# Cross-attention and MXFP8 feed-forward: the setup's work in another order, rope tables on GpSimd and ScalarE

## What was changed

ScalarE does its tile work of a slot ahead of the leading step instead of after it; SP issues its ring loads ahead of the leading step and one slot earlier. The rope tables are multiplied on GpSimd and scaled on ScalarE instead of on VectorE. The gate matrix is inverted in quarters, each right behind its scan, and its first four tiles are read from the scanned copy, so that the first ring load is dropped. The scans of ctx and w_out move back by one slot, those of up_w and down_w by three.

```diff
--- before
+++ after
...
-        SEEN_AT = (0, 6, 11)
-        TOP_AT = (0, 8, 13)
-        SCALE_AT = (0, 10, 15)
+        SEEN_AT = (0, 9, 14)
+        TOP_AT = (0, 11, 16)
+        SCALE_AT = (0, 13, 18)
         EXCHANGE = ((PG, PG + 1), (PC, PU + 1), (PD, PD + 1))
...
+
+        def ring_count(q):
+
+            return 16 * (q // 2 + q % 2)
...
                 sp.dma_start(dst[:], src).then_inc(consts_in, 16)
-            load_ring(0)
+            load_ring(1)
             early_steps(0, step)
+            load_ring(2)
             sp.dma_start(ctx_all.rearrange("p (b c) -> p b c", c=CK),
                          ctx_in.rearrange("b t c -> t b c")).then_inc(ctx_all_in, 16)
-            load_ring(1)
             sp.dma_start(scan_wo.rearrange(rows_of, k=512), w_out.rearrange(row_major, p=P)).then_inc(wo_in, 16)
             sp.dma_start(scan[1].rearrange(rows_of, k=512), up_w.rearrange(row_major, p=P)).then_inc(up_in, 16)
             sp.wait_ge(ctx_seen, 1)
             sp.dma_start(scan[2].rearrange("p (n k) -> p n k", k=I), down_w.rearrange(row_major, p=P)
                          ).then_inc(down_in, 16)
             for i in range(1, SLOTS):
-                early_steps(i, step)
-                q, odd = divmod(i + 4, 4)
-                if odd == 0 and 2 <= q < SLOTS // 4:
+                q, odd = divmod(i + 5, 4)
+                if odd == 0 and 3 <= q < SLOTS // 4:
                     if q - 2 == WO_AT // 4:
                         sp.wait_ge(w_t, 4 * q - 4)
                     else:
                         sp.wait_ge(w_y, rounded(4 * q - 4))
                     load_ring(q)
+                early_steps(i, step)
             sp.wait_ge(setup_done, 1)
...
                         if t == WO_AT:
-                            pe.wait_ge(ring_in[(t // 4) % 2], 16 * (t // 8 + 1))
+                            pe.wait_ge(ring_in[(t // 4) % 2], ring_count(t // 4))
                         src = ring[(t // 4) % 2][:, t % 4, :]
...
+            act.wait_ge(tab_ready, 1)
+            act.wait_ge(tab_fac, 1)
+            for table in (rope_c, rope_s):
+                for at, factor in ((slice(0, NH), FQ), (slice(NH, NQK), FK)):
+                    last = nc.scalar.activation(table[:, at, :], table[:, at, :], ACT.Copy, scale=factor)
+            last.then_inc(tab_done, 1)
+
             for i in range(SLOTS + 2):
                 if i == SCALE_AT[1] + 1:
                     act.wait_ge(fac_ready, 1)
-                early_steps(i, step)
                 if i < SLOTS and not is_wo(i):
...
                     nc.scalar.activation(dst(0), src, ACT.Identity, scale=scale).then_inc(w_hi, 1)
+                early_steps(i, step)
...
+            pool.wait_ge(norm_in, 32)
+            pool.wait_ge(angles_in, 32)
+            nc.gpsimd.tensor_tensor(rope_c[:], norm_b, cos_sb[:].unsqueeze(1).broadcast_to([P, NQK, HD]), ALU.mult)
+            nc.gpsimd.tensor_tensor(halves(rope_s[:]), rot(norm_b),
+                                    sin_sb[:].rearrange("p (o two e) -> p o two e", o=1, two=2)
+                                    .broadcast_to([P, NQK, 2, HD // 2]), ALU.mult).then_inc(tab_ready, 1)
+
             for i in range(-2, SLOTS + 1):
+                if i == 0:
+                    pool.wait_ge(tab_done, 1)
                 t = i + 2
                 if t < SLOTS and not is_wo(t):
                     w, n = matrix(t)
-                    if n == 0:
-                        pool.wait_ge(w_inv, w + 1)
-                    if t % 4 == 0:
-                        pool.wait_ge(ring_in[(t // 4) % 2], 16 * (t // 8 + 1))
+                    if w == 0 and n % 4 == 0:
+                        pool.wait_ge(w_inv, n // 4 + 1)
+                    if w > 0 and n == 0:
+                        pool.wait_ge(w_inv, w + 4)
+                    if t % 4 == 0 and t >= 4:
+                        pool.wait_ge(ring_in[(t // 4) % 2], ring_count(t // 4))
                     if rounded(t) >= 4:
                         pool.wait_ge(w_d, rounded(t) - 3)
-                    nc.gpsimd.tensor_tensor(blocks(wy[rounded(t) % 4]), blocks(ring[(t // 4) % 2][:, t % 4, :]),
+                    raw = ring[(t // 4) % 2][:, t % 4, :] if t >= 4 else scan[0][:, 512 * t:512 * t + 512]
+                    nc.gpsimd.tensor_tensor(blocks(wy[rounded(t) % 4]), blocks(raw),
                                             spread(wblk[w][:, 1, n * NB:(n + 1) * NB], NB), ALU.mult
...
-            def inverses(w):
+            def inverses(w, rows):
                 blk = wblk[w]
-                link(v.tensor_scalar(blk[:, 0, :], blk[:, 0, :], 1.0 / FP8_MAX, SCALE_FLOOR, ALU.mult, ALU.max))
-                link(v.reciprocal(blk[:, 1, :], blk[:, 0, :]))
+                link(v.tensor_scalar(blk[:, 0, rows], blk[:, 0, rows], 1.0 / FP8_MAX, SCALE_FLOOR, ALU.mult, ALU.max))
+                link(v.reciprocal(blk[:, 1, rows], blk[:, 0, rows]))
                 v.sem_inc(w_inv, 1)
...
-                if i == 1:
+                if i == 2:
                     v.wait_ge(ctx_all_in, 16)
                     link(v.tensor_reduce(col(peak, PC), ctx_all, AX, ALU.max, apply_absolute_value=True))
                     v.sem_inc(ctx_seen, 1)
-                if i == 2:
+                if i == 3:
                     v.wait_ge(wo_in, 16)
...
                         matrix_peak(w)
-                        inverses(w)
+                        inverses(w, slice(0, TILES * NB))
                 for n in (1, 2):
...
                                  ALU.mult, ALU.mult))
-            v.wait_ge(angles_in, 32)
-            link(v.tensor_tensor(rope_c[:], norm_b, cos_sb[:].unsqueeze(1).broadcast_to([P, NQK, HD]),
-                                 ALU.mult))
-            link(v.tensor_tensor(halves(rope_s[:]), rot(norm_b),
-                                 sin_sb[:].rearrange("p (o two e) -> p o two e", o=1, two=2)
-                                 .broadcast_to([P, NQK, 2, HD // 2]), ALU.mult))
-            for table in (rope_c, rope_s):
-                link(v.tensor_scalar(table[:, 0:NH, :], table[:, 0:NH, :], FQ, None, ALU.mult))
-                link(v.tensor_scalar(table[:, NH:NQK, :], table[:, NH:NQK, :], FK, None, ALU.mult))
+            v.sem_inc(tab_fac, 1)
             for q in range(4):
                 v.wait_ge(gate_in[q], 16)
                 look_at(0, q)
-            matrix_peak(0)
-            inverses(0)
+                rows = slice(q * TILES * NB // 4, (q + 1) * TILES * NB // 4)
+                link(v.tensor_reduce(gate_tops[:, q:q + 1], wblk[0][:, 0, rows], AX, ALU.max))
+                inverses(0, rows)
+            link(v.tensor_reduce(col(peak, PG), gate_tops[:], AX, ALU.max))
+            v.sem_inc(su_peak, 1)
             tops(0)
```

More of the change, by code:

```diff
@@ L101, in bass_xattn_ffn @@
         spread_top = sb("spread_top", [P, P], F32)
+        gate_tops = sb("gate_tops", [P, 4], F32)
         PQ, PK, PG, PC, PO, PU, PD = range(7)
         FQ, FK, FS, FV, FW, FO, FTH, FFL, FWO, FTMP = (fac[:, n:n + 1] for n in range(10))
-        AREA = 24700
+        AREA = 24692
         area = sb("area", [P, AREA], F32)
@@ L202, in bass_xattn_ffn @@
         norm_in = sem("norm_in")
+        tab_ready = sem("tab_ready")
+        tab_fac = sem("tab_fac")
+        tab_done = sem("tab_done")
         ctx_all_in = sem("ctx_all_in")
```

## The program it belongs to

```python
# x (32,128,512), ctx (32,128,128); 16 query heads, 4 key/value heads of width 32; I = 2048
def attn(q, k, v, q_norm_w, k_norm_w, w_out):
    q, k = rms_norm(q, q_norm_w), rms_norm(k, k_norm_w)
    q, k = rope(q), rope(k)                       # cos/sin tables, rotate_half
    return (softmax(causal(q @ k.T / sqrt(32))) @ v) @ w_out.T
def mx_dequant(t):                                # blocks of 32 along the last dim
    s = maximum(max_abs(block) / 448, 1e-30)
    return fp8_e4m3(block / s) * s
def mx_linear(x, w):
    return mx_dequant(x) @ mx_dequant(w).T
x = x + attn(layernorm(x), ctx, ctx, ...)
h = silu(mx_linear(ln(x), gate_w)) * mx_linear(ln(x), up_w)      # gate_w, up_w: (2048,512)
out = x + mx_linear(h, down_w)                                   # down_w: (512,2048)
```

## The kernel as it stood

| | |
|---|---|
| median of 3 runs | 1428.61 us |
| profiled execution: its own time / span | 1428.65 us / 1426.8 us |
| mean granted TensorE clock | 0.953 |
| PE, DVE, ACT, POOL busy | 87%, 77%, 51%, 72% of the span |
| chain that ended last | PE 76%, DVE 10%, POOL 4%, issue 4%, ACT 3% |

### Profiler output for the unedited kernel

The page is one execution under the profiler, slowest core; times in us unless marked ns, Lnnn a source line. Parts: engine busy times, 40 slices in busy tenths (PEclk is TensorE's granted clock), DMA queues, the critical chain, the costliest instruction groups (busy, mean ns, idle before and its releaser), DMA issues.

```text
span 1426.8 us, 26286 instructions
## 1 busy us (share of the span) xinstructions
PE 1240.4 (87%) x7510; PEld 628.0 (44%) x7510; DVE 1092.6 (77%) x2233; ACT 730.8 (51%) x1541; POOL 1021.4 (72%) x964
## 2 busy tenths in 40 slices
PE   0133443999999999999999999999999999999997
PEld 0122332445444544444445444444445454544443
DVE  7897776788787878787878787888887888775553
ACT  1235565455555555555555555555555555542221
POOL 2457787587777778788877777777777777765553
PEclk9995566899999999999999999999999999999998
DMA  9726543345544455455444444544454555452212
GB/s 322 270 76 123 125 125 82 76 110 113 114 112 113 116 116 116 116 116 115 111 110 113 111 116 116 116 114 111 115 113 111 110 118 102 108 99 60 60 45 52
DMA packets 400759, 162.73 MB, mean 114 GB/s; under 512 B 364352, under 2 KB 368832, under 8 KB 399680
## 3 DMA queue, kind: packets, MB, share of 16 engines
q1 hardware_dynamic: 400704, 162.08, 47.4%
HBM read 57.15 MB, written 16.78 MB: 52 GB/s over the span
## 4 chain that ended last, share of the span: by engine, by line
PE 76%; DVE 10%; POOL 4%; issue 4%; ACT 3%; SPq 2%; DMA 2%; POOLq 0%; DVEq 0%; ACTq 0%
PE bk_gate L604 7%; PE bk_gate L606 7%; PE bk_gate L605 7%; PE bk_up L604 7%; PE bk_up L605 7%; PE bk_up L606 7%; PE bk_acc L604 7%; PE bk_acc L606 7%; PE bk_acc L605 7%; PE bk_row L604 2%; PE bk_row L606 2%; PE bk_row L605 2%; PE bk_s L564 2%; DVE area L1159 2%; DVE area L1168 2%
## 5 line engine op out<-in xcount | busy, mean ns | idle before, releaser
L779 POOL TENSOR_TENSOR area<-area 128x512 f32<-128x512 f32 x128 | 134.9, 1054 | 144.8 <-DVE area L915 144.8
L667 ACT ACTIVATE area<-area 128x128 f32<-128x128 f32 x512 | 162.8, 389 | 122.2 <-DVE area L895 122.1
L656 ACT ACTIVATE bk_ht<-area 128x512 f32<-128x512 f32 x128 | 77.0, 602 | 285.8 <-POOL area L794 285.8
L784 POOL TENSOR_TENSOR area<-area 128x512 f16<-128x512 f32 x128 | 148.3, 1158 | 97.6 <-ACT area L686 97.6
L604 PE MATMUL bk_acc<-down_t,area 128*128 128x512 f16 x512 | 195.0, 381 | 5.9 <-DMA area<-area 5.9
L604 PE MATMUL bk_gate<-gate_t,area 128*128 128x512 f16 x512 | 195.1, 381 | 1.5 <-DVE down_t L1165 1.4
L605 PE MATMUL bk_gate<-gate_t,area 128*128 128x512 f16 x512 | 195.1, 381 | 0.0
L606 PE MATMUL bk_gate<-gate_t,area 128*128 128x512 f16 x512 | 195.1, 381 | 0.0
L605 PE MATMUL bk_acc<-down_t,area 128*128 128x512 f16 x512 | 194.8, 381 | 0.0
L606 PE MATMUL bk_acc<-down_t,area 128*128 128x512 f16 x512 | 194.8, 380 | 0.0
L604 PE MATMUL bk_up<-up_t,area 128*128 128x512 f16 x512 | 194.1, 379 | 0.0
(11 more groups left out here) (164 smaller groups left out, 2741.2 us busy)
## 6 DMA issues: line engine op xcount, KB each, us to landing
area<-in_x_dram SPq DMA_DIRECT2D x64, 256.0 KB, 2.9
area<-area SPq DMA_TRANSPOSE x512, 2.7
x_scratch<-area SPq DMA_DIRECT2D x32, 256.0 KB, 2.2
area<-x_scratch SPq DMA_DIRECT2D x32, 256.0 KB, 2.7
out_dram<-area SPq DMA_DIRECT2D x32, 256.0 KB, 2.1
gate_t<-in_L_ffn_gate_w_dram SPq DMA_DIRECT2D x4, 1024.0 KB, 10.0
area<-in_L_ffn_gate_w_dram SPq DMA_DIRECT2D x4, 1024.0 KB, 13.1
up_t<-in_L_ffn_up_w_dram SPq DMA_DIRECT2D x1, 4096.0 KB, 18.9
```

Of the source, the lines that this page charges most:

```text
L667: last = nc.scalar.activation(sm[kc % 2][:, n, :], sm[kc % 2][:, n, :], ACT.Exp, bias=nmax[kc % 2][:, n:n + 1])
L779: nc.gpsimd.tensor_tensor(blocks(hd), blocks(yq[(c - 1) % 2]), spread(hm[(c - 1) % 2], NB), ALU.mult).then_inc(hd_ready, 1)
L784: nc.gpsimd.tensor_tensor(hdp[:, 1, :], hd, hdp[:, 0, :], ALU.subtract).then_inc(hlo_ready, 1)
```

## On the chip

About level: a run takes 0.18% less time than it did.

The changed kernel took 1426.12 us (median of 20 runs, 1424.17 to 1427.34) against 1428.88 us of the kernel before: ratio 0.9982, 95% interval 0.9975 to 0.9989. That is 2.8 us off, where 20 were predicted; 1426 lies above the range of 1396 to 1422.

What follows compares the result with a forecast made beforehand. The prediction took the in-order VectorE queue to bound weight preparation. Terms of -12 (Abs wait), -5 (scans), -2 (start) and -1 us (ring loads) sum to -20 us, giving 1409 us, between 1396 and 1422.

Steps and rivals of the forecast that it cites:

- what bounds the stage: Weight preparation, first 253 us: the in-order VectorE queue bounds it, time taken from it comes off the end, steady steps unchanged.
- VectorE's wait of 25.5 us for ScalarE's Abs: Weight preparation: with Abs ahead of the leading step the wait nearly vanishes; half counted as given back, -12 us.
- the way to the slower side: Leading steps: exponentials behind the copy waiting for transposes delay GpSimd, 1.5 us in each of 24, 1434 us; slower 0.07.
- the later scans of the raw matrices: Weight preparation: up_w's scan blocks VectorE 5.6 us for its DMA; three slots later tiles fill the hole, -5 us.
- the start: Setup's start: rope tables off VectorE save 3.4 us, quartered inverses cost about 1, gate DMAs may hold scans; -2 us.
- the earlier ring loads: Weight preparation: loads issued a slot earlier take up to 4.9 + 4.6 us of GpSimd's waits, mostly beside the path; -1 us.

## Afterwards

### Why the prediction was wrong

The change puts ScalarE's tile work of a slot (Abs, then the high-half copy) ahead of the leading attention step, moves the scans of the raw matrices back, and takes rope tables off VectorE. It was forecast to gain 20 us (1409 us, between 1396 and 1422) and gained 2.8 us (1428.88 to 1426.12). The main cause is ScalarE's new order: it was to bring 12 us and brought nothing, because the high-half copy, which waits for other engines, was moved ahead together with Abs.

**Right: what bounds the stage.** The prediction held that VectorE's queue bounds the preparation of the weights, about the first 250 us, and that the steady steps behind it do not change. Over eight kernels the steady work began between 242.69 and 256.44 us, behind VectorE's last weight tile each time, while all that follows took 1171.6 to 1173.3 us.

**Wrong, and the main cause: VectorE's wait of 25.5 us for ScalarE's Abs "should nearly vanish", half of it given back, -12 us.** ScalarE's new order is worth nothing as it was made. With the old order put back alone the kernel took 1425.72 us, as much as with the new one. Two facts were left out of the sum. First, the high-half copy moved ahead of the step together with Abs. It waits for TensorE's transposes, which wait for GpSimd's tile product, so ScalarE now stood idle ahead of the copy for 81.6 us in all, against 43.2 us with the old order put back (in one slot for 4.11 us, the last 1.8 us of them with the row maximum already there), and the exponentials and the copy of the attention output came late. VectorE got a new wait of 6.5 us for the latter and waited 10.3 us for the attention product where it waited 3.5 us with the old order: 13.3 us lost, against 12.6 us won on Abs (28.2 to 15.6 us). Moving only that copy behind the step again brought 1419.48 us, 6.6 us less than the change. Second, the wait for Abs did not vanish; it was still 15.6 us, 9.9 us less than before the change: it passed to the next slot, whose Abs stands behind the same leading step. With Abs one slot further ahead as well that wait was zero and the time 1415.94 us; but VectorE's waits together fell by only 1.1 us more, most of them turning into waits for the copy. The prediction had named the chain through the high-half copy as the way to the slower side. Its mechanism was right and its size, 1.5 us for each of 24 leading steps, too large: 13.3 us of losses are 0.6 us for each (an estimate). Its 1434 us did not follow from its words either, since the sum sets the 36 us against the 25.5 us instead of beyond them, and adds 3 us that no row gives. The chain belonged in the sum, where a discount of one half stood instead.

**Right: the later scans of the raw matrices, -5 us.** VectorE's wait for the DMA of up_w fell from 5.6 to 0.4 us. With the scans in their old slots the kernel took 1431.15 us, 5.0 us more. This is the whole of the measured gain; the rest of the change costs 2.6 us against the kernel before. That the size came out as forecast is partly luck: in that kernel VectorE waited only 3.1 us for up_w, as its tiles began 2.1 us later than before the change, and 2.2 us for the DMA of ctx, which the forecast did not count.

**Wrong: the start, with the rope tables off VectorE and the gate matrix inverted in quarters, -2 us.** VectorE's first rounding came 2.21 us later, at 28.23 instead of 26.02 us. The terms, from the two timelines: the tables are gone, -3.29 us; two VectorE operations on 128x2 values took 0.98 and 1.46 us instead of 0.17 each while GpSimd multiplied the tables, +2.10; from the first scan to the first rounding 17.13 instead of 14.50 us, +2.63, where "about 1 more" was forecast for the quarters (with the gate inverses whole again it was 14.51 us); and the norm weights landed 0.77 us later. With the tables back on VectorE, the time was 1426.48 us; with the gate inverses whole too, 1427.22 us; neither is a difference. VectorE reached the scan of up_w at about 45 us: it waited 0.4 us for it in the changed kernel, 1.5 us with both put back, and not at all with only the tables put back, where it came 0.5 us later. As the DMA stands, an earlier start would mostly wait there.

**The account.** VectorE's waits from 24 us on fell by 4.0 us (48.0 to 44.0) and its tiles began 2.2 us later: 1.8 us, against 2.1 us in the traces. The -1 us for the earlier ring loads was not tried alone. GpSimd's 4.9 + 4.6 us of waits for up_w and down_w tiles are no longer in its list, but GpSimd's waits turned out to be no measure of the path: its wait for ScalarE's cast was 31.0 us in the changed kernel and 31.2 us in the one that was 6.6 us faster.

### What to carry to other kernels

When work is moved ahead in an in-order queue, ask for each moved instruction what it waits for, and not only who waits for it: an operation with a ready input may go first, one at the end of a chain through two other engines should stay behind. Price a removed wait by following the waiting engine to its next wait for the same producer, since a producer that is busy with a long step can be met again one slot later: of 25.5 us of waits for Abs, 15.6 us stayed. A scan that waits for a large DMA is cheap to move behind other ready work (5.0 us here), and as long as it still has to wait, work taken off ahead of it only lengthens that wait.

### What the runs showed of the hardware

VectorE's TENSOR_SCALAR on 128x2 values took 0.17 us alone and 0.98 and 1.46 us beside GpSimd's TENSOR_TENSOR on 128x640. They ended at 8.64 and 10.13 us, and GpSimd's two operations at 8.61 and 10.11 us: each ended only when the GpSimd operation did. A TENSOR_REDUCE on 128x128 in the same stretch took 0.29 us, as long as without GpSimd at work. The Trainium skill, "SBUF — State Buffer", section "SBUF: two separate sides", describes an exclusive lock on a port pair that VectorE (in a two-port mode or with two SBUF inputs) and GpSimd share, with the loser blocked for the whole instruction. The trace agrees with the block, down to operations of two elements per partition (0.98 and 1.46 us instead of 0.17 us); in which mode these ran, no run here shows.

The clock granted to TensorE in the setup was not the same from trace to trace. In the kernel before it was 1.00 (2.4 GHz) from 90 to 110 us, 0.60 on average in the next 10 us, and 0.50 (1.2 GHz) from 120 to 170 us. In the changed kernel, and in the one with ScalarE's order put back, it was 1.00 from 90 to 170 us. With only the copy moved back it was 0.79 on average from 100 to 110 us and 0.50 from 110 to 130 us. TensorE had been busy 5.45, 4.96, 4.99 and 4.43 of the 10 us from 100 to 110 us in these four. The kernel with the lower clock was the faster one (1419.48 us against 1426.12 us), so the clock in the setup does not explain the order of these times. Executions of one kernel differ in it too: of the changed kernel's 20, 7 had a mean granted clock of 0.949 to 0.952 and a median of 1426.38 us, and 13 one of 0.971 to 0.977 and a median of 1425.51 us. The two profiled executions compared above, before and after, had 0.953 and 0.974.
